# A two-layer language model tower with routed experts: rows gathered by inverted slots instead of scattered, results put at rank x 2048 + token

**Profile.** How to read it: one execution, slowest core, us unless ns; L and a number is a source line. 1 busy time by engine, 2 the same in 40 slices (tenths; PEclk the granted TensorE clock), 3 DMA queues, 4 the chain that set the end, 5 groups by cost and what they waited for, 6 DMA issues and landing times. The chain is left out here.

```text
span 1553.5 us, 23931 instructions
## 1 busy us (share of the span) xinstructions
PE 1232.8 (79%) x7712; PEld 688.8 (44%) x7712; DVE 792.4 (51%) x1712; ACT 673.1 (43%) x943; POOL 283.4 (18%) x470
## 2 busy tenths in 40 slices
PE   4848999999985999474385999999999973699960
PEld 3422333333374888321142233333336663588850
DVE  3757888888643000235684788888851132000012
ACT  3504666666740333144060566666674120333310
POOL 3540000000004100320072000000001007100026
PEclk9967999999985999787586899999999975799985
DMA  6130111111143455201113011111100003365633
GB/s 94 32 132 15 33 32 30 31 31 31 45 135 112 134 182 183 76 6 42 59 56 107 22 32 32 31 31 31 31 2 32 1 1 132 94 197 170 194 123 107
DMA packets 69324, 111.09 MB, mean 72 GB/s; under 512 B 19544, under 2 KB 41708, under 8 KB 69004
## 3 DMA queue, kind: packets, MB, share of 16 engines
q1 hardware_dynamic: 61788, 93.02, 19.3%
q0 software_dynamic: 7296, 16.66, 4.2%
q10 hardware_dynamic: 176, 0.59, 0.1%
HBM read 79.00 MB, written 30.93 MB: 71 GB/s over the span
## 5 line engine op out<-in xcount | busy, mean ns | idle before, releaser
L657 DVE TENSOR_REDUCE arena<-PS 128x1 f32<-128x512 f32 x768 | 490.9, 683 | 107.9 <-PE PS L523 104.9
L603 ACT ACTIVATE arena<-PS 128x1024 f32<-128x1024 f32 x384 | 391.4, 1024 | 184.8 <-PE PS L533 183.3
L523 PE MATMUL PS<-arena 96*128 96x512 bf16 x768 | 304.8, 407 | 65.0 <-DMA arena<-qparts 25.7
L533 PE MATMUL PS<-arena 99*128 99x512 bf16 x768 | 232.5, 386 | 3.5 <-ACT arena L603 1.5
L545 PE MATMUL PS<-arena 128*32 128x256 f32 x3072 | 207.1, 387 | 0.1
L523 PEld LDWEIGHTS PS<-arena 96*128 96x128 bf16 x768 | 72.6, 98 | 294.9 <-DVE arena L657 203.5
L1059 DVE COPY arena<-PS 128x384 f32<-128x384 f32 x34 | 19.0, 558 | 328.4 <-PE PS L999 328.4
L999 PE MATMUL PS<-arena 128*128 128x192 f32 x816 | 141.6, 330 | 1.6 <-DVE arena L1059 1.6
L999 PEld LDWEIGHTS PS<-arena 128*128 128x128 f32 x816 | 131.7, 190 | 12.8 <-issue 12.8
L545 PEld LDWEIGHTS PS<-arena 128*32 128x32 f32 x3072 | 80.5, 109 | 116.3 <-ACT arena L603 56.0
L1038 ACT ACTIVATE arena<-PS,arena 128x256 f32<-128x256 f32 x204 | 78.2, 482 | 86.8 <-PE PS L989 86.8
(11 more groups left out here) (166 smaller groups left out, 1252.9 us busy)
## 6 DMA issues: line engine op xcount, KB each, us to landing
arena<-in_moe_w SPq DMA_DIRECT2D x68, 576.0 KB, 4.1
arena<-xsort POOLq DMA_DIRECT2D x34, 192.0 KB, 4.7
ysort<-arena SPq DMA_DIRECT2D x34, 192.0 KB, 4.0
kparts<-arena SPq DMA_DIRECT2D x24, 192.0 KB
qparts<-arena SPq DMA_DIRECT2D x24, 192.0 KB
arena<-kparts SPq DMA_DIRECT2D x48, 96.0 KB
arena<-qparts SPq DMA_DIRECT2D x48, 96.0 KB
xsort<-zrow SPq DMA_DIRECT2D x1, 3648.0 KB, 22.1
```

Source lines behind the costliest of these rows:

```text
L523: pe.matmul(PS[:, SQ_BANK[x % 2][half], :], KQ[1][s][0:KA, qb * P:(qb + 1) * P], KQ[0][s][0:KA, half * 512:(half + 1) * 512], start=True, ...
L533: last = pe.matmul(PS[:, 2 + 2 * (x % 2) + half, :], KQ[0][s][:, kb * P:(kb + 1) * P], KQ[1][s][:, half * 512:(half + 1) * 512], start=Tru ...
L603: act.activation(PR[:, x % 8, :].rearrange("p (a b) -> p a b", a=2), PS[:, 2 + 2 * (x % 2):4 + 2 * (x % 2), :], ACT.Exp).then_inc(sem("k_t ...
L657: v.tensor_reduce(MH[:, s, qb, half:half + 1], PS[:, SQ_BANK[x % 2][half], :], AX, ALU.max).then_inc(sem("max_part"), 1)
```

**Old kernel.**

- median of 3 runs: 1550.91 us (1549.07 to 1551.36)
- the profiled execution: 1555.02 us, span 1553.5 us
- PE / DVE / ACT / POOL busy: 1232.8 / 792.4 / 673.1 / 283.4 us
- chain that ended last: POOL arena L1067: 2.1% of the span
- chain that ended last: POOL xsort L888: 1.9% of the span
- L999 PE MATMUL: x816, 141.6 us busy
- L1059 DVE COPY 128x384: x34, 558 ns each
- turn of one tile in the second mixture, on the chain: starts at 1349.17 us, the next at 1357.79 us
- its pieces: L977, L987, L989, L999: 0.44, 2.60, 1.50, 4.10 us

**Task.**

```python
# first mixture; x = layernorm(h)
routes = argmax(softmax(x @ Ws + bs)); p = max(softmax(x @ Ws + bs))
y = gelu(x @ W1[routes] + b1[routes]) @ W2[routes] + b2[routes]
h = h + y * p
...
# second mixture; xm = layernorm(x) with gain and bias
topv, topi = top_k(xm @ gate_w.T + gate_b, 2)
gates = softmax(topv)
for e in range(4):
    moe_out += comb[..., e] * (gelu(xm @ exp_w1[e] + exp_b1[e]) @ exp_w2[e] + exp_b2[e])
return x + moe_out            # and the block input is added to the result
```

**Modification.** The sorted copies of input and result are dropped. The slot of each token is inverted on chip: slot = 128 x hi + lo; a bfloat16 one-hot of lo (128 wide, one VectorE operation per block and rank) is multiplied by a one-hot of hi that carries the token's number in two parts, and the product in PSUM gives, per slot, the token (TOK) and the destination rank x 2048 + token (DEST); slots that hold no token get rows past 4096. SyncE stores the normalised rows in plain order (`xrows`). GpSimd gathers each tile's 256 rows with two indirect transfers and puts its result to `yrows` with two more. The bias b2 is fetched per tile and added as the result leaves PSUM. After the last tile, plain loads of 512 rows per group and rank bring the results back. The kept state of the second layer is loaded and added to H in the router instead of after the experts, and `xsort` is no longer filled with zeros.

```diff
+        HIF = at([P, 2 * NB], F32)
+        LOF = at([P, 2 * NB], F32)
+        HII = at([P, 2 * NB], I32)
+        LOI = at([P, 2 * NB], I32)
+        VA = at([P, 2 * NB], F32)
+        VB = at([P, 2 * NB], F32)
+        EQ = at([P, 2 * NB * 2 * max(NT)], BF16)
+        RHS = at([P, 2 * NB * 4 * max(NT)], BF16)
+        OLO = at([P, 2 * NB, P], BF16)
+        DF = at([P, 2 * max(NT)], F32)
+        DEST = at([P, 2 * max(NT)], I32)
+        TOK = at([P, 2 * max(NT)], I32)
+        B2s = at([P, 2, D], F32)
...
+        XROWS = [dram(f"xrows{l}", [T, D], F32) for l in range(2)]
+        YROWS = [dram(f"yrows{l}", [2 * T + NT[l] * R, D], F32) for l in range(2)]
...
-            if l == 0:
-                sp.wait_ge(sem("zeros_set"), 1)
-                for n in range(2):
-                    sp.dma_start(XSORT[n].rearrange("(j p) d -> p j d", p=P), zrow[:, :].unsqueeze(1).broadcast_to([P, NT[n] * R // P, D]))\
-                      .then_inc(sem("rows_zeroed"), 16)
...
-            pe.wait_ge(sem("gates"), 1)
-            for b in range(NB):
-                last = pe.transpose(PS[0:E, 1 + b // 4, b % 4 * P:(b % 4 + 1) * P], GT[:, b, 0:E], ident[:, :])
-                if b % 4 == 3:
-                    last.then_inc(sem("gates_turned"), 1)
-            for b in range(NB):
-                pe.wait_ge(sem("gates_rows"), b // 4 + 1)
-                if b >= 3:
-                    pe.wait_ge(sem("b2_added"), b - 2)
-                pe.matmul(PS[:, 5 + b % 3, 0:D], GTT[0:E, b * P:(b + 1) * P], b2[l][:, :], start=True, stop=True)\
-                  .then_inc(sem("b2_weighted"), 1)
+            KB, w = TOPK[l] * NB, 4 * NT[l]
+            for n in range(KB):
+                pe.wait_ge(sem("slot_onehot"), n + 1)
+                last = pe.matmul(PS[:, 7, 0:w], OLO[:, n, :], RHS[:, w * n:w * (n + 1)], start=n == 0, stop=n == KB - 1)
+            last.then_inc(sem("slots_placed"), 1)
...
-            v.tensor_copy(SLOT[:, 0:KB], SLF[:, 0:KB]).then_inc(sem("slots_ready"), 1)
-            nt = NT[l]
+            nt, w = NT[l], 2 * NT[l]
+            slot, hi, lo, hif, lof, va, vb = (x[:, 0:KB] for x in (SLOT, HII, LOI, HIF, LOF, VA, VB))
+            deep = lambda x: x.unsqueeze(2).broadcast_to([P, KB, w])
+            eq = EQ[:, 0:KB * w].rearrange("p (n j) -> p n j", j=w)
+            rhs = RHS[:, 0:2 * KB * w].rearrange("p (n q j) -> p n q j", q=2, j=w)
+            c(v.tensor_copy(slot, SLF[:, 0:KB]))
+            c(v.tensor_scalar(hi, slot, 7, None, ALU.logical_shift_right))
+            c(v.tensor_scalar(lo, slot, P - 1, None, ALU.bitwise_and))
+            c(v.tensor_copy(hif, hi))
+            c(v.tensor_copy(lof, lo))
+            c(v.tensor_tensor(va, tokc[:, 0:KB], hif, ALU.subtract))
+            c(v.tensor_scalar(vb, lof, -1.0, pcol[:, 0:1], ALU.mult, ALU.add))
+            c(v.tensor_tensor(eq, iota[:, 0:w].unsqueeze(1).broadcast_to([P, KB, w]), deep(hif), ALU.is_equal))
+            c(v.tensor_tensor(rhs[:, :, 0], eq, deep(va), ALU.mult))
+            c(v.tensor_tensor(rhs[:, :, 1], eq, deep(vb), ALU.mult))
+            for n in range(KB):
+                v.tensor_scalar(OLO[:, n, :], iota[:, :], LOF[:, n:n + 1], None, ALU.is_equal).then_inc(sem("slot_onehot"), 1)
+
             c(v.tensor_tensor(GE[:, 0:nt, te], iota[:, 0:nt].unsqueeze(2).broadcast_to([P, nt, E]),
                               TINC[:, te].unsqueeze(1).broadcast_to([P, nt, E]), ALU.is_ge))
             c(v.tensor_reduce(TEF[:, 0:nt], GE[:, 0:nt, te], AX, ALU.add))
             v.tensor_scalar(TE[:, 0:nt], TEF[:, 0:nt], float(E - 1), None, ALU.min).then_inc(sem("tile_experts"), 1)
-
+            v.wait_ge(sem("slots_placed"), 1)
+            c(v.scalar_tensor_tensor(DF[:, 0:w], PS[:, 7, 0:w], float(P), spare[:, 0:w], ALU.mult, ALU.add))
+            c(v.tensor_tensor(DEST[:, 0:w], PS[:, 7, w:2 * w], DF[:, 0:w], ALU.add))
+            v.tensor_scalar(TOK[:, 0:w], DEST[:, 0:w], T - 1, None, ALU.bitwise_and).then_inc(sem("tokens_ready"), 1)
...
-                v.tensor_tensor(gt, sel[:, 0], wide(GK[:, 0, :]), ALU.mult).then_inc(sem("gates"), 1)
             else:
 
                 c(v.tensor_scalar(t1[:, :], t2[:, :], 1.0, None, ALU.add))
                 c(v.reciprocal(GK[:, 0, :], t1[:, :]))
                 c(v.tensor_tensor(GK[:, 1, :], t2[:, :], GK[:, 0, :], ALU.mult))
-                c(v.tensor_tensor(ex, sel[:, 1], wide(GK[:, 1, :]), ALU.mult))
-                c(v.tensor_tensor(l2, sel[:, 0], wide(GK[:, 0, :]), ALU.mult))
-                v.tensor_tensor(gt, ex, l2, ALU.add).then_inc(sem("gates"), 1)
-            for b in range(NB):
-                v.wait_ge(sem("b2_weighted"), b + 1)
-                v.tensor_tensor(H[:, b, :], PS[:, 5 + b % 3, 0:D], H[:, b, :], ALU.add).then_inc(sem("b2_added"), 1)
-
-        def router_pool(pool, l):
-            pool.wait_ge(sem("slots_ready"), 1)
-            pool.wait_ge(sem("rows_zeroed"), 32)
-            for n in range(TOPK[l] * NB):
-                pool.indirect_dma_start(XSORT[l], bass.IndirectOffsetOnAxis(ap=SLOT[:, n:n + 1], axis=0), XT[:, n % NB, :], None)\
-                    .then_inc(sem(f"scattered{l}"), 16)
-            pool.wait_ge(sem(f"scattered{l}"), 16 * TOPK[l] * NB)
+                v.wait_ge(sem("h_back"), 16)
+                c(v.tensor_tensor(H[:, :, :], H[:, :, :], HK[:, :, :], ALU.add))
+
+        def by_block(a):
+            return a.rearrange("(b p) d -> p b d", p=P)
+
+        def router_sp(sp, l):
+            if l == 1:
+                sp.dma_start(HK[:, :, :].rearrange("p b d -> p (b d)"), H_KEPT).then_inc(sem("h_back"), 16)
+            sp.wait_ge(sem("ln_scaled"), NB)
+            sp.dma_start(by_block(XROWS[l]), XT[:, :, :]).then_inc(sem("rows_stored"), 16)
...
+            def last_bias(e, s):
+                sp.dma_start(B2s[:, s, :], W[3][bass.ds(e, 1)].broadcast_to([P, D])).then_inc(sem(f"mlp_v{s}"), 16)
+
             sp.wait_ge(sem("tile_experts"), 1)
             for x in range(2):
                 e = expert(0, x)
                 first_layer(e, x)
                 second_layer(e, x)
+                last_bias(e, x)
 
             def body(i, x):
                 if there(i, x + 2, l):
@@ -934,34 +949,36 @@
                     first_layer(e, x % 2)
                     sp.wait_ge(sem("mlp_down"), 4 * i + 2 * (x + 1))
                     second_layer(e, x % 2)
-                sp.wait_ge(sem("y_evac"), 2 * i + x + 1)
-                if isinstance(i, int):
-                    j = 2 * i + x
-                    dst = YSORT[l][R * j:R * (j + 1), :]
-                else:
-                    dst = YSORT[l][bass.ds(2 * R * i + R * x, R), :]
-                sp.dma_start(dst.rearrange("(r p) d -> p r d", p=P), YB[:, x % 2, :, :]).then_inc(sem(f"y_stored{x % 2}"), 16)
+                    sp.wait_ge(sem("y_evac"), 2 * i + x + 1)
+                    last_bias(e, x % 2)
...
         def moe_pool(pool, l):
-            def load(i, x):
-                if isinstance(i, int):
-                    j = 2 * i + x
-                    src = XSORT[l][R * j:R * (j + 1), :]
-                else:
-                    src = XSORT[l][bass.ds(2 * R * i + R * x, R), :]
-                pool.dma_start(XIN[:, x % 2, :, :], src.rearrange("(r p) d -> p r d", p=P)).then_inc(sem(f"x_loaded{l}_{x % 2}"), 16)
-
-            load(0, 0)
-            load(0, 1)
-
-            def body(i, x):
-                if there(i, x + 2, l):
-                    pool.wait_ge(sem("tile_turned"), 2 * i + x + 1)
-                    load(i, x + 2)
-
-            tile_steps(pool, l, body)
+            def gather(j):
+                for r in range(2):
+                    c = 2 * j + r
+                    pool.indirect_dma_start(XIN[:, j % 2, r, :], None, XROWS[l], bass.IndirectOffsetOnAxis(ap=TOK[:, c:c + 1], axis=0))\
+                        .then_inc(sem(f"x_loaded{l}_{j % 2}"), 16)
+
+            def put_rows(j):
+                pool.wait_ge(sem("y_evac"), j + 1)
+                for r in range(2):
+                    c = 2 * j + r
+                    pool.indirect_dma_start(YROWS[l], bass.IndirectOffsetOnAxis(ap=DEST[:, c:c + 1], axis=0), YB[:, j % 2, r, :], None)\
+                        .then_inc(sem(f"y_put{l}_{j % 2}"), 16)
+
+            pool.wait_ge(sem("rows_stored"), 16)
+            pool.wait_ge(sem("tokens_ready"), 1)
+            gather(0)
+            gather(1)
+            pool.wait_ge(sem("tile_turned"), 1)
+            gather(2)
+            for j in range(NT[l]):
+                if j + 3 < NT[l]:
+                    pool.wait_ge(sem("tile_turned"), j + 2)
+                    gather(j + 3)
+                put_rows(j)
...
-            pe.wait_ge(sem("gates_rows"), NG)
-            pe.wait_ge(sem("b2_added"), NB)
+            pe.wait_ge(sem("tokens_ready"), 1)
...
-                v.tensor_copy(YB[:, s, :, :], PS[:, 7, 0:2 * D].rearrange("p (r d) -> p r d", r=2)).then_inc(sem("y_evac"), 1)
```

(100 more changed lines are left out.)

**After the run.** New time over old: 0.9566, so faster.

The changed kernel takes 1484.91 us, median of 4 runs (1482.57 to 1486.42), against 1551.13 us for the kernel before beside it: ratio 0.9566, 95% interval 0.9542 to 0.9589.

A forecast was written before the change was run, and what follows sets the result against it. GpSimd's serial indirect transfers were taken to bound the kernel around both mixtures, TensorE inside the tile loops (8.6 us a tile). 1551 less 74 us saved plus 5 given back: 1482 us, between 1466 and 1508.

The forecast's parts named there:

- From the slots to TensorE's first turn: Before each mixture: inversion and two gathers replace the serial scatters, minus 14 us in the first, minus 28 in the second.
- The chain of VectorE operations that inverts the slots: Before the second mixture: small, wide, one-hot and closing VectorE operations take some 16 us; 10 in the first mixture.
- the 32 one-hots: In the slot inversion before the second mixture: about 6.5 us, at an estimated 0.2 each.
- the small operations: In the slot inversion: six small chained VectorE operations take 2.5 us, at 0.42 from start to start.
- the first two gathers: Between slot inversion and first tile: 1.3 us to issue plus about 2.8 to land.
- After the last tile: Behind each mixture: puts, plain loads, sums and store replace serial gathers, minus 24 us in the second, minus 8 in the first.
- the plain loads: After the second mixture: 3.1 MB at the zero fill's 165 GB/s take 19 us, possibly half of that.
- the last sums and the store: End of the second mixture, after the plain loads: the forecast left only some 6 us for them.
- Tile loops: Both mixtures, 34 tiles: a stall of 0 to 0.4 us per tile gives back 0 to 14 us, 5 taken.
- a gather would queue behind the puts of an earlier tile: GpSimd's queue in the tile loops: the second gather starts some 13.2 us into a two-tile stretch of 17.3 us.
- The forecast's upper end: Tile loops: a gather taking 4.7 us lands at 17.9; stall 0.4 us per tile, 14 us over 34 tiles.
- The strongest way to a slower kernel: Tile loops: indirect issues take about 2.9 us, not 1.28; tiles 11.6 us, 102 lost against 74 won, ending at 1579 us.

**Why the prediction was right, and which of its terms were off.**

The kernel became faster, by 66.2 us in the medians and 70.0 in the profiled spans, where 69 were forecast (1482 us against the measured 1484.91). The sum was right partly by luck, because terms missed in opposite directions: by the stretches of the profiled executions the way from the slots to the first tile gave 9.6 us less than forecast in the two mixtures together, the part after the last tile 6.4 us more, and the tile loops cost 3.5 us less.

**The main cause: GpSimd's indirect transfers, issued one after another while TensorE had nothing to do, left the critical path.** Before, 32 scatters 1.28 us apart stood ahead of the second mixture and 32 gathers behind it, and half as many around the first. With the scatters and the sorted copy alone put back, the kernel took 1523.4 us instead of 1484.9; with the gathers alone put back, 1533.8 us. In both, the stretch that grew is the one that the serial issues fill (44.8 us of scatters, 39.4 us of gathers in the second mixture). These two add up to 87.4 us, more than the 66.2 gained, because each brought delays that the kernel before did not have: the scatters some 4 us beside VectorE's new work, the gathers 5.8 and 7.1 us between GpSimd's last put and its first gather, and the tile loops were 4.0 and 2.4 us longer in the two kernels. The saving is not in the number of transfers: GpSimd issues 136 of them in the tile loops where it issued 96 outside them, and its busy time rose from 283.4 to 298.5 us.

**From the slots to TensorE's first turn: forecast minus 14 and minus 28 us, measured minus 9.5 and minus 22.9.** The chain of VectorE operations that inverts the slots was put at 16 us in the second mixture and took 13.5: the 32 one-hots took 6.36 us (0.2 each, as estimated), but the small operations start 0.2 us apart and not 0.42. The term that was mis-sized is what follows, the first two gathers, put at 1.3 us to issue plus about 2.8 to land, 4.1 in all: it measured 12.4 us in the second mixture and 9.5 in the first. Two things that the change itself brought together made it so:

- The addition of the kept state (3.36 us on VectorE, both inputs in SBUF) now runs as the first gather is issued. That issue took 4.06 us; with the addition moved to a later gap of VectorE it took 1.04, and the first tile came 3.05 us sooner. The clue lay in the trace of before, where one gather issue stands beside the same addition:

```profile
1508.20 3.36 DVE L1338 TENSOR_TENSOR H<-H,arena 128x3072 f32<-128x3072 f32 x1 [7.18 <-DMA arena<-h_kept]
1508.44 3.94 POOL L1067 DMA_INDIRECT arena<-ysort,arena  x1 [0.32 <-issue]
```

The Trainium skill (SBUF — State Buffer, Who interferes with whom) says that a VectorE instruction with two SBUF inputs contends with a GpSimd instruction that reads SBUF, and that the second one waits; the trace agrees with it, since the issue began 0.21 us after the addition began and ended 0.91 us after the addition ended, and its row numbers are read from SBUF.

- The 2.3 MB of weights for the first two tiles are fetched in the same microseconds as the first gathers, since both wait for the end of the router. Before, they were fetched during the scatters. The second gather landed 7.1 us after its start, with the DMA engines 78% busy in that time; with the weights fetched 13 us ahead of the gathers it landed after 2.6 us, the engines 26% busy, and 4.1 us came off each mixture (the kernel took 1476.7 us instead of 1484.9). With both delays taken away the second mixture's way from the slots to the first turn fell from 26.3 to 19.3 us, near the 20 that were forecast, and the kernel took 1473.8 us.

**After the last tile: forecast minus 24 and minus 8, measured minus 29.1 and minus 9.3.** The mechanism was right, and the plain loads were priced too dear. They were put at the rate at which the kernel before filled its sorted copy with zeros, 165 GB/s, 19 us for 3.1 MB. Eight loads of 384 KB were issued from 1463.98 on, and the last had landed at 1472.44: 8.5 us, or 372 GB/s (3.15 MB / 8.46 us). But the forecast left only some 6 us for the last sums and the store behind the loads, and they took 11.1: 24 of the 32 sums on VectorE (about 0.33 us each, to 1480.46) stand behind the last landing, and the store follows. So a miss of 10.5 us one way and of 5 the other leaves the 5.1 us gained beyond the forecast.

**Tile loops: forecast 0 to 14 us given back in both mixtures together, 5 taken; measured 0.4 and 1.1.** That a gather would queue behind the puts of an earlier tile was right: in the second mixture the gathers for tile 4 are issued at 1311.56, after the puts of tile 0 at 1308.96 and 1310.27. The second of them started at 1312.85, a gather landed after 3.7 us at the median, and the turn that needs it came at 1316.71, so it was just in time. The margin is thin: with the gathers behind the tiles put back, in a loop that was the same, this gather took 4.82 us to land, and TensorE stood 1.1 us before that turn. The forecast's upper end was also counted too high by its own numbers: a landing at 17.9 us in a stretch of 17.3 for two tiles is 0.3 us a tile, not 0.4, and so some 10 us, not 14. 17 tiles took 8.645 us each, against 8.638 before. Most of the 1.1 us is the first tile, whose first twelve products took 4.70 us against 3.74. That is TensorE's clock: after its idle time the granted clock was 0.50, the 1.2 GHz level, in both kernels, and it rose to 2.4 GHz about 7.5 us after the first turn of the mixture in the changed kernel and 5.6 us after it in the kernel before. Over the twelve products the mean granted clock was 0.56 against 0.71, and 4.70 x 0.56 = 2.63 us is nearly what 3.74 x 0.71 gives and what twelve take at full clock (2.59).

**The strongest way to a slower kernel**, as the prediction saw it, was that each indirect issue in the loops takes about 2.9 us beside the weight traffic. It did not happen: puts took 0.99 us and gathers 1.02 at the mean, and from 1316 to 1333 us, with the DMA engines 68% busy, each took 0.96 to 1.00. In the profiled executions of the seven kernels of this case only six indirect issues took over 1.3 us (2.1 to 4.1), and each stands beside a VectorE operation with two operands in SBUF.

**What was not run alone:** the bias matmuls dropped from the router and the bias added as the result leaves PSUM. Before, those matmuls ran from 1285.2 to 1299.3, while the scatters did, so they were not on the path there.

**What to carry to other kernels.**

Indirect transfers have a price per issue on GpSimd (1.28 us here), so their place matters more than their number: move them to where another engine is the bottleneck, and see that the queue order still lets the loads come in time. Then look at what the released engine meets at its new start: here two delays, 3 us once and 4 us in each mixture, came only from what had been put beside the first gathers, and moving an addition and three small operations took 11 us off. And price a bulk load from a row of the same kind of transfer, not from a single large write, and count what has to follow the last landing.

**What the runs showed of the hardware that was not expected.**

- One indirect issue on GpSimd took 4.06 us beside a 3.36 us VectorE addition of two SBUF operands, and 1.04 us without it. Beside a 1.43 us wide one-hot operation, again with two SBUF operands, one took 2.12 us. Each time the issue ended 0.82 to 0.91 us after the VectorE operation did, nearly the length of a whole issue.
- A gather of 128 rows landed in 2.6 us with the DMA engines 26% busy and in 7.1 us beside 2.3 MB of weights, at 78%, although the weights were issued by another engine.
- From the end of GpSimd's last put to its next indirect transfer, in the following phase, 5.8 to 7.1 us passed, where SyncE could start its loads after 1.4 us.
